# Attention's value matmuls: two key blocks in every second head, in the order 0, 3, 1, 2

### What is the reference?

```python
qkv = target @ w_qkv
q, k, v = jnp.split(qkv, 3, axis=-1)          # each to (b, 16 heads, 512, 16)
scores = jnp.einsum('bhqd,bhkd->bhqk', q, k) * (1.0 / np.sqrt(HD))
scores = scores * causal - (1.0 - causal) * NEG
attn = jax.nn.softmax(scores, axis=-1)
out = jnp.einsum('bhqk,bhkd->bhqd', attn, v)
...
s = attention(xn) @ w_proj + b_proj + xn, layer-normed
g = _silu(_L0_ffn_ref(xn, ...))
x = x + s * g                                 # the kernel's output
```

### What was edited?

The four key blocks of a group are taken in the order 0, 3, 1, 2. Two of them are issued in each odd step (0 with 3, then 1 with 2) and none in the even steps, the first pair 13 steps after the group's first head, not 12. ScalarE's placing of the next sequence's values in `v_aug` follows the same order and begins one step later.

```diff
-    ROWS_LAG, EXP_LAG, PV_LAG, SUMS_LAG, TOKENS_LAG = 4, 7, 12, 15, 17
+    ROWS_LAG, EXP_LAG, PV_LAG, SUMS_LAG, TOKENS_LAG = 4, 7, 13, 15, 17
+    KEY_ORDER = (0, 3, 1, 2)
...
-    PLACE_STEP = 9
+    PLACE_STEP = 10
...
-            def values(b, g, j):
-
-                if j == 0:
+            def values(b, g, n):
+
+                j = KEY_ORDER[n]
+                if n == 0:
...
-                    pe.wait_ge(vaug_done, TT * b + j + 1)
+                    pe.wait_ge(vaug_done, TT * b + n + 1)
...
-                                     start=(j == 0), stop=(j == TT - 1))
+                                     start=(n == 0), stop=(n == TT - 1))
...
-                        if c == 0 and (it := at(t, PV_LAG, b, cur, prev)):
-                            values(it[0], it[1] // 4, it[1] % 4)
+                        if c == 0 and t % 2 == 1 and (it := at(t, PV_LAG, b, cur, prev)):
+                            for n in range(2):
+                                values(it[0], it[1] // 4, it[1] % 4 + n)
...
-            def place_v(b, j):
+            def place_v(b, n):
+                j = KEY_ORDER[n]
                 act.wait_ge(v_loaded, 16 * (b + 1))
-                at_least(act, pv_done, TT * (4 * b - 1) + j + 1)
+                at_least(act, pv_done, TT * (4 * b - 1) + n + 1)
```

### What does the profiler show before the change?

One profiled execution on the slowest core, in us unless ns is written; L12 is line 12 of the kernel. 1 busy time (PEld: TensorE's weight loads), 2 busy tenths in 40 slices (PEclk: granted clock), 3 DMA queues, 4 the chain that ended last, 5 costly groups with the idle time before them and its releaser, 6 DMA issues.

```text
span 667.3 us, 15503 instructions
## 1 busy us (share of the span) xinstructions
PE 602.3 (90%) x4350; PEld 381.7 (57%) x4351; DVE 490.2 (73%) x1209; ACT 385.0 (58%) x785; POOL 380.4 (57%) x699
## 2 busy tenths in 40 slices
PE   3899996879999999969999999999999999999962
PEld 2685442769888888734446555455454454555431
DVE  5746644237788888798787887898888978988525
ACT  2674333322333333329787796886977969869841
POOL 5440775158888888833334464655654645546572
PEclk9999999789999999969999999999999999999977
DMA  8899999665222222102112323233132232330212
GB/s 258 293 302 300 297 336 365 132 112 154 64 63 71 70 64 63 49 32 66 41 49 76 94 72 97 71 99 97 38 115 83 72 95 76 100 97 10 91 42 89
DMA packets 61658, 78.34 MB, mean 117 GB/s; under 512 B 8850, under 2 KB 49714, under 8 KB 61618
## 3 DMA queue, kind: packets, MB, share of 16 engines
q1 hardware_dynamic: 58354, 68.92, 34.4%
q0 software_dynamic: 3264, 8.94, 4.1%
HBM read 44.59 MB, written 31.36 MB: 114 GB/s over the span
## 4 chain that ended last, share of the span: by engine, by line
PE 47%; POOL 19%; issue 12%; DVE 9%; DMA 6%; ACT 3%; SPq 2%; POOLq 1%; DVEq 1%; ACTq 0%
PE psum L1019 11%; PE psum L1004 9%; PE psum L984 8%; PE psum L1062 5%; POOL sorted_x L408 5%; POOL factor L673 4%; POOL ends L683 3%; PE psum L325 3%; PE psum L985 3%; DVE mx L1164 3%; POOL factor L677 3%; DMA XN<-in_x 2%; PE psum L1044 2%; ACT region L1108 2%; PE psum L1033 2%
## 5 line engine op out<-in xcount | busy, mean ns | idle before, releaser
L1108 ACT ACTIVATE region<-psum,scales 128x512 f32<-128x512 f32 (+1 forms) x384 | 220.7, 616 | 66.5 <-PE psum L1004 63.4
L1164 DVE TENSOR_REDUCE mx<-psum 128x1 f32<-128x512 f32 (+3 forms) x512 | 223.2, 482 | 44.9 <-PE psum L985 40.2
L1267 POOL TENSOR_SCALAR_AFFINE_SELECT region<-region 128x384 f32<-128x384 f32 x128 | 68.3, 533 | 158.8 <-ACT region L1108 158.4
L984 PE MATMUL psum<-work 96*128 96x512 f16 (+3 forms) x512 | 142.9, 307 | 6.4 <-DVE mx L1164 5.9
L1004 PE MATMUL psum<-work 98*128 98x512 f16 (+3 forms) x512 | 132.3, 301 | 0.0
L1019 PE MATMUL psum<-region,v_aug 128*32 128x512 f32 (+3 forms) x1024 | 96.2, 449 | 10.7 <-issue 4.5
L985 PE MATMUL psum<-mask_b,ident_b 128*128 128x128 bf16 x512 | 100.7, 223 | 0.0
L1004 PEld LDWEIGHTS psum<-work 98*128 98x128 f16 x512 | 44.6, 97 | 67.7 <-ACT region L1108 57.5
L726 PE MATMUL psum<-region,ends 128*128 x312 | 74.5, 382 | 0.6 <-issue 0.3
L755 ACT ACTIVATE ends<-ends 128x256 f32<-128x256 f32 x39 | 16.3, 417 | 99.4 <-POOL ends L685 99.4
L984 PEld LDWEIGHTS psum<-work 96*128 96x128 f16 x512 | 50.5, 99 | 31.9 <-DVE mx L1164 13.5
(11 more groups left out here) (142 smaller groups left out, 999.4 us busy)
## 6 DMA issues: line engine op xcount, KB each, us to landing
region<-in_w SPq DMA_DIRECT2D x16, 512.0 KB, 7.5
split_qk<-work SPq DMA_DIRECT2D x32, 256.0 KB, 8.8
work<-split_qk SPq DMA_DIRECT2D x128, 64.0 KB, 2.3
sorted_x<-ends SPq DMA_DIRECT2D x10, 514.0 KB, 6.8
sorted_g<-ends SPq DMA_DIRECT2D x39, 128.0 KB, 1.7
ends<-sorted_x SPq DMA_DIRECT2D x35, 128.5 KB, 2.1
v_all<-work SPq DMA_DIRECT2D x8, 512.0 KB, 6.2
work<-split_qk SPq DMA_DIRECT2D x32, 128.0 KB, 2.4
```

Source lines behind the costliest of these rows:

```text
L984: t_.matmul(psum[:, bank, col:col + n], q_stack[0:M_ROW, h, i * P:n], k_stack[0:M_ROW, h, 0:n], start=True, stop=False)
L1108: a.activation(probs[:, slot, c * T:c * T + n], psum[:, EXP_BANK + c, 0:n], ACT.Exp, scale=scales[:, 2:3]).then_inc(exp_done, 1)
L1164: last = v.tensor_reduce(mx[:, i, h:h + 1], psum[:, MAX_BANK + c, col:col + (i + 1) * P], axis=AX_X, op=ALU.max)
L1267: g_.affine_select(out=three, in_=three, compare_op=ALU.is_ge, fill=0.0, base=0, pattern=[[0, 3], [1, P]], channel_multiplier=-1)
```

### What were the times without the change?

| | before |
|---|---|
| time, median of 3 runs | 665.56 us (665.40 to 665.82) |
| profiled execution | 669.07 us, span 667.3 us |
| granted TensorE clock, mean | 0.969 of full speed |
| TensorE busy (matmul) | 602.3 us, 90% |
| VectorE busy | 490.2 us, 73% |
| ScalarE busy | 385.0 us, 58% |
| GpSimd busy | 380.4 us, 57% |
| value matmuls (L1019) | 96.2 us busy in 1024 records, the first at 308.2 us, the last at 643.0 us |

### Did it help?

Run time went up by 0.65%.

The changed kernel takes 670.50 us (median of four runs, 669.91 to 670.62) against 665.48 us before: 1.0065 of the time before, 95% interval 1.0038 to 1.0092, so slower by 2.5 to 6.1 us.

What follows compares the result with a forecast made beforehand. The prediction took TensorE to bound the kernel where the change acts, busy 38.49 of 40 us. Its terms summed as 665.6 - 12 - 7 + 5 = about 652 us, 8 times in 10 between 643 and 662.

Steps and rivals of the forecast that it cites:

- Call overhead: Value calls on TensorE: 64 of 128 now follow another directly and drop 0.15 to 0.25 us each, 12 us off.
- First calls' waits: TensorE's idle time before value matmuls, 10.7 us, mostly at a group's first call: one head later inputs are ready, 7 us off.
- Give-back: Light heads: VectorE and ScalarE, three banks each, now and then run dry in the pair and hold TensorE up, 5 us on.
- the strongest one to the other side: Pair starves VectorE, each of 64 light heads stalls TensorE 0.4 us: 26 us lost, about 672 us; slower had chance 0.08.

### Why the prediction failed

A body is one sequence's attention, 16 steps with one head's scores in each; the changed kernel's even steps have no value call and are called light, its odd ones have a pair. A step is held while TensorE waits in it.

The prediction was 652 us (643 to 662), faster with a chance of 0.86; the kernel became slower, 670.50 against 665.48 us. Its sum had three terms: 12 us of call overhead saved, 7 us of waits ahead of a group's first value call removed, and 5 us given back because a pair would starve VectorE and ScalarE. The first two came true, at 14.7 and 7.7 us. The third was mis-sized, about 25 us and not 5, and it alone turned the result.

**Call overhead, 12 us off.** A pair of calls takes 1.22 us from its start to the next matmul's, where 0.36 and 1.00 us had been read for calls of 128 and 512 columns, and it has one lead-in of 0.15 us less, where 0.06 passes otherwise: 0.14 + 0.09 = 0.23 us per pair, 64 pairs, 14.7 us. The value matmuls' busy time fell from 96.2 to 82.2 us.

**First calls' waits, 7 us off.** TensorE's idle time before value matmuls fell from 10.7 to 2.1 us, 8.6 us. Leaving out the wait for the very last group's mask (2.98 us before, 2.13 after), nothing of it was left, and 7.7 us were saved.

**Give-back, 5 us on.** Together the first two make 14.7 + 7.7 = 22.4 us. At the last head's start the changed kernel was 2.35 us behind, so about 25 us were given back where TensorE waits elsewhere.

The prediction had named this way as the strongest one to the other side, with 26 us (0.4 us in each of 64 light heads) and 672 us, and had given it too little weight. That its 26 us come so near is partly luck, for the holds are far from even: 0.4 us in steps 6, 8, 10 and 12 of every body, 0.6 to 0.7 in steps 0 and 14, 0.13 in step 2 and 1.65 us in step 4, 4.6 us per body. The sum had the two engines run dry only "now and then". The trace shows a hold in every light step, and for VectorE it is not always a running dry: from step 4 to step 6 it never waited for TensorE, it was late with its own list. The longest hold, step 4's wait for the residual that VectorE adds to the projection, the prediction did not name; before the change 0.43 us of it were to be seen, behind a value call of 1.09 us.

What misled was a share of busy time: VectorE busy for 35 of 40 us looked like room for the 1.8 us that eight pairs save TensorE per body, but VectorE's room lay where TensorE kept it waiting, and pairs make these waits longer (its idle time before maxima grew from 44.9 to 55.5 us) without adding any room in the light steps. The prediction's own figures were a warning: it put VectorE's maxima at 1.74 us per head and TensorE's way from one value call to the next at 1.50 us, so that a light step that cannot end ahead of VectorE is held for 0.24 us; over 64 light heads that is an estimate of 15 us, three times the 5 us given back.

**The main cause.** Value calls are work of TensorE's that needs neither VectorE nor ScalarE while it runs, and a call per head filled time in which TensorE would have waited for these two. The pairs moved this work out of the even steps into the odd ones. There it costs its full time (odd steps together 20.33 to 25.29 us per body), while the even steps could not shrink by as much (23.77 to 19.26 us), because VectorE and ScalarE cannot be more than three banks behind and need their 1.7 us per head there (maxima 220.5 us and exponentials 216.7 us over 128 heads). These runs bear on it:

- With VectorE's maxima taken over half of the columns, 1.11 us per head and not 1.74, the held steps 6 and 10 fell from 1.79 to 1.39 us and the changed kernel's body from 44.52 to 42.79 us; the same edit took the old kernel's body from 44.10 to 43.13 us. So relieved, the change is a gain, 655.89 against 659.61 us; the intervals of the two times (0.9814 to 0.9883 and 0.9858 to 0.9931 of before) overlap by a little, the bodies do not. VectorE's maxima are thus shown to be what turned the gain into a loss. They are not the whole of what was given back: 0.34 us per body is far from the 2.8 us (22.4 over eight bodies) of the two savings, and the light steps were still held for 2.9 of 4.6 us.
- With only the 128-column block moved back into the light steps, steps 6 and 10 took 1.80 to 1.85 us with it and 1.79 without, and the body fell to 44.0 us: the block cost almost nothing where TensorE was held. In step 2, held for only 0.13 us, it cost 0.28 us. The time, 669.31 us beside 667.97 of the kernel before (ratio 1.0009, 0.9972 to 1.0047), is too coarse to show this.
- With the pairs in the even steps, one step earlier, the body fell to 43.52 us and the time to 665.75 us beside 667.97 us of the kernel before on that chip (ratio 0.9971, 0.9937 to 1.0004, which just includes no change): by the bodies pairing did not lose, its place did.
- Step 4's hold, 1.65 us, is the chain from the projection in step 3 over VectorE's maxima, row splits, statistics and residual to the transposes that need the same bank. With the statistics taken over 32 columns and not 256 it lost 0.46 us. But one pair of the body moved into it gained only 0.15 us per body, for the wait came back as 0.34 and 0.54 us in steps 5 and 6: VectorE was just as late.

Steps 8 and 12 are held by ScalarE's copy and exponentials, with VectorE's row splits 0.15 us behind them: exponentials over half of the columns took these steps from 2.10 to 1.94 us. A run with both engines lighter was not made, so that the rest of the hold, about 0.2 us in each, is read from the trace only. Step 0's hold has 0.36 us in which the transposes of the row maxima wait for ScalarE's copy of the attention's outputs out of their bank. With the shorter exponentials that wait went, but 0.16 us for VectorE's row splits and 0.36 us for its maxima came in its place, and the step grew from 2.29 to 2.50 us.

Open is a part of the 5 us: 2.35 us are there at the last head's start and 3.3 us at the end of the last mask; the other 1.7 us lie within what the last outputs, profiled at a lower clock before the change, don't let one compare.

The Trainium skill, in "Perfetto Trace Analysis", section "Optimization Strategy", says that the same gap repeated through a stretch on the engine that should be saturated can mean too few buffers for the next tile. The trace shows such a gap: TensorE's 0.29 us ahead of VectorE's maxima returned in steps 6 and 10 of every steady body, with three banks for the maxima. It went when VectorE took 1.11 us per head, which shows that the banks came free too late, and not that more of them would help. More banks were not tried: the scores, the outputs and the transposes take all eight.

### What carries over to other kernels?

Work that needs no other engine is worth most where its engine would wait; before moving it, read per step what each neighbour has to do and how many buffers it may fall behind, not the average busy share. A step from which work is taken gets shorter only down to its neighbours' time for that step, while the step that receives it grows by the whole. If a saving is certain and the give-back is an estimate, price the give-back per step, with the longest chain in each, before netting the two.

### What did the runs show of the hardware?

Back-to-back value calls pay the fixed part of about 0.15 us once: 640 columns took 1.22 us, and 0.21 us per 128 columns holds across the boundary between the calls. The Trainium skill, in "FP8 and Floating Point Precision", section "TensorE Precision Notes", states that true FP32 goes through the array in four passes; as an estimate from that, 4 x 128 columns at 2.4 GHz are 0.213 us. The trace agrees: at a granted clock of 1.00 a block of four heads, each on 32 output partitions, took 0.21 us per 128 columns here, and the output projection, also FP32 and on all 128 output partitions, 1.78 us for four matmuls of 256 columns, 0.22 us per 128. So four heads' matmuls together cost no more than one matmul over the same columns.

The granted clock can fall in the midst of attention: with only the 128-column block moved back and with the exponentials over half of the columns it averaged 0.86 over 500 to 512 us. In both traces TensorE had waited in step 4, for 1.53 and 1.43 us up to 504.67 and 504.21 us, and was busy again when the clock fell to 0.50 (1.2 GHz) over 506 to 508 us; it was back at 1.00 from 509 us on, and the body was 1.5 and 1.6 us longer. In the other bodies of both traces the same wait was followed by no fall, so what sets it off stays open.
